# A four-layer graph network on one core: setup reordered into the first batches, first-layer window sums paired in column groups, slot sums brought to node rows by products

**Profiler page.** One profiled execution on the slowest core, in us unless ns is written; L12 is line 12 of the kernel. 1 busy time (PEld: TensorE's weight loads), 2 busy tenths in 40 slices (PEclk: granted clock), 3 DMA queues, 4 the chain that ended last, 5 costly groups with the idle time before them and its releaser, 6 DMA issues.

```text
span 1641.7 us, 76758 instructions
## 1 busy us (share of the span) xinstructions
PE 1482.3 (90%) x32002; PEld 1319.8 (80%) x32002; DVE 1296.2 (79%) x2308; ACT 472.7 (29%) x1305; POOL 895.4 (55%) x910
## 2 busy tenths in 40 slices
PE   3999999999888887899999999757899999999995
PEld 3999989998755556899989999624788888888884
DVE  8689989998799996466656666455789999999997
ACT  0122222222288884133333333232111111111110
POOL 1466766666100000577777777300777777777772
PEclk9999999999699997899999999855999999999997
DMA  4889989998100004777777777259565565655651
GB/s 146 312 307 320 316 291 318 319 325 278 47 0 0 0 0 35 199 237 240 232 222 233 232 235 240 74 212 361 158 196 180 181 202 175 198 185 180 202 175 42
DMA packets 206504, 320.23 MB, mean 195 GB/s; under 512 B 44800, under 2 KB 186368, under 8 KB 198272
## 3 DMA queue, kind: packets, MB, share of 16 engines
q1 hardware_dynamic: 176086, 311.87, 56.7%
q0 software_dynamic: 28768, 7.61, 4.1%
q10 hardware_dynamic: 1610, 0.18, 0.1%
HBM read 207.46 MB, written 112.12 MB: 195 GB/s over the span
## 4 chain that ended last, share of the span: by engine, by line
PE 48%; DMA 18%; DVE 16%; issue 10%; POOL 2%; ACT 2%; SPq 1%; DVEq 1%; ACTq 0%; POOLq 0%
PE psum L1460 33%; DMA rows<-rows,row_ring 11%; DVE room L971 7%; DMA wide_room<-edge_codes 3%; PE psum L1473 3%; POOL rows L586 2%; DMA rows<-attr 2%; PE psum L1419 2%; DVE msg L1117 2%; PE psum L1488 1%; PE psum L1493 1%; PE psum L1491 1%; PE psum L1505 1%; PE psum L1706 1%; DMA rows<-in_x,row_ring 1%
## 5 line engine op out<-in xcount | busy, mean ns | idle before, releaser
L586 POOL DMA_INDIRECT rows<-rows,row_ring x651 | 644.0, 989 | 556.3 <-issue 533.2
L1460 PE MATMUL psum<-xparts,room 128*128 128x80 bf16 x22785 | 873.6, 203 | 15.4 <-DVE masked L1049 6.1
L1460 PEld LDWEIGHTS psum<-xparts,room 128*128 128x128 bf16 x22785 | 843.2, 101 | 36.3 <-issue 29.4
L586 POOL DMA_INDIRECT rows<-in_x,row_ring x248 | 243.6, 982 | 164.3 <-issue 99.1
L1049 DVE TENSOR_TENSOR masked<-psum,in_group 128x720 f32<-128x720 f32 (+2 forms) x186 | 155.5, 836 | 121.9 <-PE psum L1460 110.5
L971 DVE TENSOR_TENSOR room<-catT,src_codes 128x1792 bf16<-128x1792 f16 x124 | 161.9, 1345 | 8.9 <-issue 8.1
L724 ACT CAST room<-psum 128x1000 bf16<-128x1000 f32 x186 | 158.0, 889 | 36.1 <-PE psum L1588 35.9
L1028 DVE TENSOR_SCALAR room<-room,block_code 128x1152 bf16<-128x1152 f16 x310 | 160.6, 521 | 3.7 <-DMA room<-edge_codes 3.5
L1473 PE MATMUL psum<-wrel_parts,wide_room 90*128 90x256 bf16 x1302 | 152.9, 273 | 0.0
L1473 PEld LDWEIGHTS psum<-wrel_parts,wide_room 90*128 90x128 bf16 x1302 | 122.3, 98 | 25.1 <-issue 11.7
L1588 PE MATMUL psum<-room 128*128 128x200 bf16 x806 | 105.4, 257 | 37.4 <-ACT room L724 26.0
(11 more groups left out here) (193 smaller groups left out, 1338.3 us busy)
## 6 DMA issues: line engine op xcount, KB each, us to landing
pick_one_hots<-room SPq DMA_DIRECT2D x62, 1440.0 KB
room<-pick_one_hots SPq DMA_DIRECT2D x62, 1120.0 KB
room<-pick_one_hots SPq DMA_DIRECT2D x62, 800.0 KB
room<-pick_one_hots SPq DMA_DIRECT2D x31, 640.0 KB
rows<-attr SPq DMA_DIRECT2D x25, 765.0 KB, 7.9
room<-edge_codes SPq DMA_DIRECT2D x62, 288.0 KB
room<-pick_one_hots SPq DMA_DIRECT2D x31, 480.0 KB
wide_room<-edge_codes SPq DMA_DIRECT2D x62, 224.0 KB
```

The source lines that it names most:

```text
L586: nc.gpsimd.indirect_dma_start(rows[:, q, t, 0:width], None, table_of(layer), bass.IndirectOffsetOnAxis(row_ring[:, q, t:t + 1], 0)).then_ ...
L1460: last = nc.tensor.matmul(picked_rows(layer, q)[:, t, :], one_hots[:, q, j, t * P:(t + 1) * P], xparts[:, j, k, :], start=j == 0 and k == ...
```

**Timings so far.**

| what | value |
| --- | --- |
| median of the runs | 1642.2 us |
| profiled execution, its own time | 1643.55 us |
| its span, mean granted TensorE clock | 1641.7 us, 0.941 |
| PE / PEld busy | 1482.3 us (90%) / 1319.8 us (80%) |
| DVE / POOL / ACT busy | 1296.2 us (79%) / 895.4 us (55%) / 472.7 us (29%) |
| layer 0: first pick matmul to last `spread` addition | 51.86 to 424.2 us |
| third batch's picks begin | 67.45 us |

**Reference program.**

```python
x = layernorm(x + L0(x))      # clip(x + segment_sum(x[src] * edge_weight * weight, dst) + x * self_loop_weight, 0, 1)
x = layernorm(x + L1(x))      # mean = segment_sum(x[src], dst) / max(count, 1); mean @ W_l.T + b_l + x @ W_r.T
x = layernorm(x + L2(x))      # m = segment_sum(edge_emb[type8] @ x[src], dst); a GRU cell of (m, x)
x = layernorm(x + L3(x))      # msg = (x[src] @ W_rel[type90]) * e, e = [x[src] Ws.T, edge_attr Ws.T, x[dst] Ws.T] @ Wa.T
                              # h_out = segment_sum(msg, dst)
```

**Modification.**

- Setup: source numbers are loaded first and their codes made first; `slot_first` comes by 1 transfer in place of 13; window bounds are taken from 62 slot codes in place of 806 windows; the integer edge lists live in the attribute tile's later stacks. The slot one-hots of all but the first two batches, layer 1's codes and `rows3` are made after the second batch of layer 0. ScalarE makes two of the three parts' steps of x.
- Attribute data: 14 stacks are loaded ahead of layer 0, then one stack a turn during layer 0, the rest after it. The scores are made in pieces of 14, 28, 24 and 37 stacks (before: 20, 24, 30 and 29): the first between the first picks, then after layer 0, before layer 2, and after layer 2's linear step.
- Layer 0's window products come two batches at a time, at output partitions 0 and 64, as layer 2's already did at 0 and 32.
- At the end of layers 0 to 2 a product with a summing matrix replaces the transpose, so VectorE copies one result; before, it copied one part and added the others.
- ScalarE clears `spread` (VectorE before); `in_group` is laid out group by group.

```diff
-PIECES = [(0, 20), (20, 44), (44, 74), (74, STACKS)]
-PIECE_BANK = [4, 4, 5, 4]
+PIECES = [(0, 14), (14, 42), (42, 66), (66, STACKS)]
+PIECE_BANK = [4, 5, 4, 4]
+EARLY = PIECES[0][1]
+LATE = PIECES[1][1]
...
-SIDE = 32
+SIDE = {0: 64, 2: 32}
...
+SUM_ROWS = [SIDE[0] + PARTS * D, PARTS * D + 1, SIDE[2] + D, 2 * D]
...
-        in_group = sb("in_group", [P, TILES, GROUPS], bf16)
+        in_group = sb("in_group", [P, GROUPS, TILES], bf16)
...
+        room = Room(attr[:].rearrange("p s e -> p (s e)")[:, EARLY * P:FULL_STACKS * P], (FULL_STACKS - EARLY) * P)
+        edge_i = {n: room.cut(TILES, i32) for n in ("dst", "src", "type8", "type90", "first")}
+        type90 = room.cut(TILES)
...
+        def summed(layer):
+            n = D + 1 if layer == 1 else D
+            return flat[:, 0:HI * n].rearrange("p (h c) -> p h c", c=n)
...
+            load_edges(edge_i["src"], "src", loaded["src"])
             load_edges(edge_i["dst"], "dst", loaded["dst"])
             sp.dma_start(edge_i["first"], a["first"].partition_broadcast(P)).then_inc(loaded["first"], 16)
-            load_edges(edge_i["src"], "src", loaded["src"])
-            for t in range(T):
-                sp.dma_start(slot_first[t * W:(t + 1) * W, :], a["first_by_tile"][t, :].partition_broadcast(W)).then_inc(loaded["first"], 16)
+            sp.dma_start(slot_first[:], a["first_by_slot"]).then_inc(loaded["first"], 16)
+            load_edges(edge_i["type90"], "edge_type_90", loaded["types"])
...
+            def end_setup():
+                save_codes(1)
+                sp.wait_ge(edges_done, 1)
...
+            def load_stack(i):
+                sp.dma_start(attr[:, bass.ds(i + EARLY, 1), :], a["attr_stacks"][:, bass.ds(i + EARLY, 1), :]).then_inc(loaded["attr"], 16)
+            def load_late_attr():
+                top, last = (WHOLE - FULL_STACKS * STACK) * D, FULL_STACKS
+                sp.dma_start(attr[:, LATE:last, :], a["attr_stacks"][:, LATE:last, :]).then_inc(loaded["attr"], 16)
+                sp.dma_start(attr[0:top, last, :], a["attr_top"]).then_inc(loaded["attr"], 16)
+                sp.dma_start(attr[top:top + D, last, 0:LAST], a["attr_tail"]).then_inc(loaded["attr"], 16)
+            def send_all():
+                for q in range(2):
+                    send(q, q)
+                for b in range(4):
+                    keep_lookup(b, b % 2)
+                    send(b + 2, b % 2)
+                end_setup()
+                with sp.Fori(0, TURNS - 3) as i:
+                    load_stack(i)
                     for q in range(2):
-                        keep_lookup(i * 2 + q, q)
-                        send(i * 2 + 2 + q, q)
+                        keep_lookup(i * 2 + (4 + q), q)
+                        send(i * 2 + (6 + q), q)
...
+            def clear_spread():
+                nc.scalar.copy(spread[:], zeros[:, 0:1].to_broadcast([P, SPREAD])).then_inc(spread_cleared, 1)
...
                 fill(1, 1)
+                if layer == 0:
+                    codes_out(1)
                 body(0, 0, 0, True, 0)
                 body(1, 1, 0, True, 1)
+                if layer == 0:
+                    take_scores(0)
+                    act.wait_ge(edges_done, 1)
+                    clear_spread()
...
+            nc.scalar.copy(x_part[0], by_group(x)).then_inc(x_split, 1)
+            act.wait_ge(x_split, 2)
+            nc.scalar.copy(x_part[1], by_group(square[:])).then_inc(x_split, 1)
...
+            dve.wait_ge(loaded["src"], 32)
+            link(V.tensor_copy(rows0[:], edge_i["src"]))
+            whole_of(src_a, SPAN, link)
+            link(V.scalar_tensor_tensor(src_code, src_a, -float(SPAN), rows0[:], ALU.mult, ALU.add))
+            dve.sem_inc(groups_ready, 1)
+            dve.wait_ge(loaded["scoring"], 32)
+            link(V.tensor_copy(wa_wide[:], waT[:].unsqueeze(2).to_broadcast([D, 3, P])))
+            link(V.tensor_copy(ws_rows[:].rearrange("i g k o -> i (g k) o"), ws[:].unsqueeze(1).to_broadcast([D, ROW_GROUPS * 2, D])))
+            dve.sem_inc(wide_ready, 1)
...
+            V.tensor_reduce(sum_parts[:], ident[:].rearrange("p (g c) -> p c g", c=D), AX.X, ALU.add)
+            V.tensor_copy(sum_all[:, D:D + 1], ident[:, PARTS * D:PARTS * D + 1])
+            V.tensor_reduce(sum_all[:, 0:D], ident[:, 0:PARTS * D].rearrange("p (g c) -> p c g", c=D), AX.X, ALU.add)
...
-            link(V.tensor_tensor(window, dst_f[:], starts, ALU.subtract))
-            V.tensor_reduce(bounds[:, 0:1], window, AX.X, ALU.max)
-            V.tensor_reduce(bounds[:, 1:2], window, AX.X, ALU.min)
...
+            V.tensor_reduce(bounds[0:SLOTS, 0:1], slot_code[:], AX.X, ALU.max)
+            V.tensor_reduce(bounds[0:SLOTS, 1:2], slot_code[:], AX.X, ALU.min)
...
+            dve.wait_ge(x_split, 1)
+            V.tensor_tensor(by_group(square[:]), by_group(x), x_part[0], ALU.subtract).then_inc(x_split, 1)
+            empty("bounds", lambda b: V.tensor_copy(far[:], b[0:1, 0:1]))
+            dve.sem_inc(far_ready, 1)
             is_far = dve.alloc_register("is_far_dve")
             dve.reg_load(is_far, far[0:1, 0:1])
-            whole_of(src_hi, P)
-            def by_batch(t):
-                return t.rearrange("p (b t) -> p b t", t=T)
-            V.memset(codes1[:, :, :, T:2 * DUOS], 0.0)
-            V.scalar_tensor_tensor(codes1[:, :, 0, 0:T], by_batch(src_hi), -float(P), by_batch(rows0[:]), ALU.mult, ALU.add)
-            link(V.scalar_tensor_tensor(codes1[:, :, 1, 0:T], by_batch(src_hi), float(W), by_batch(offset), ALU.mult, ALU.add))
-            dve.wait_ge(loaded["types"], 64)
-            V.tensor_copy(type8[:], edge_i["type8"])
-            V.scalar_tensor_tensor(typed_slot[:], edge_i["type8"], float(W), offset, ALU.mult, ALU.add)
-            V.scalar_tensor_tensor(rows3[:], rows0[:], float(RELS), edge_i["type90"], ALU.mult, ALU.add)
-            link(V.tensor_copy(type90, edge_i["type90"]))
-            dve.sem_inc(types_ready, 1)
-            V.tensor_tensor(gate_b[:, 0:2 * D], b_ih[:, 0:2 * D], b_hh[:, 0:2 * D], ALU.add)
-            V.tensor_copy(gate_b[:, 2 * D:3 * D], b_ih[:, 2 * D:3 * D])
-            link(V.tensor_copy(gate_b[:, 3 * D:4 * D], b_hh[:, 2 * D:3 * D]))
-            dve.wait_ge(filled, fill_no["codes1_1"] + 1)
             dve.wait_ge(loaded["w"], 32)
             dve.wait_ge(x_loaded, 32)
             dve.sem_inc(edges_ready, 1)
+            dve.wait_ge(loaded["types"], 64)
+            link(V.tensor_copy(type90, edge_i["type90"]))
+            dve.sem_inc(types_ready, 1)
+            dve.wait_ge(x_split, 3)
+            link(V.tensor_tensor(x_part[2], by_group(square[:]), x_part[1], ALU.subtract))
+            def slots_of_edges(lo, hi, link):
+                for k in range(W):
+                    last = V.tensor_scalar(onehot8[:, k, lo:hi], offset[:, lo:hi], float(k), None, ALU.is_equal)
+                link(last)
+                dve.sem_inc(slots_known, 1)
+            def codes_of_edges(link):
+                whole_of(src_hi, P, link)
+                by_batch = [t.rearrange("p (b t) -> p b t", t=T) for t in (src_hi, rows0[:], offset)]
+                V.memset(codes1[:, :, :, T:2 * DUOS], 0.0)
+                V.scalar_tensor_tensor(codes1[:, :, 0, 0:T], by_batch[0], -float(P), by_batch[1], ALU.mult, ALU.add)
+                V.scalar_tensor_tensor(codes1[:, :, 1, 0:T], by_batch[0], float(W), by_batch[2], ALU.mult, ALU.add)
+                V.scalar_tensor_tensor(typed_slot[:], edge_i["type8"], float(W), offset, ALU.mult, ALU.add)
+            def last_of_setup(link):
+                V.scalar_tensor_tensor(rows3[:], rows0[:], float(RELS), edge_i["type90"], ALU.mult, ALU.add)
+                dve.wait_ge(loaded["weights"], 16 * WEIGHTS)
+                V.tensor_tensor(gate_b[:, 0:2 * D], b_ih[:, 0:2 * D], b_hh[:, 0:2 * D], ALU.add)
+                V.tensor_copy(gate_b[:, 2 * D:3 * D], b_ih[:, 2 * D:3 * D])
+                link(V.tensor_copy(gate_b[:, 3 * D:4 * D], b_hh[:, 2 * D:3 * D]))
+                dve.sem_inc(edges_done, 1)
...
-                back = turned(c)
-                near_link(V.tensor_copy(by_bank(agg[:]), back[:, :, :, 0:D]))
-                if layer == 2:
-                    near_link(V.tensor_tensor(by_bank(agg[:]), by_bank(agg[:]), back[:, :, :, SIDE:SIDE + D], ALU.add))
-                if layer < 2:
-                    for k in range(1, PARTS):
-                        near_link(V.tensor_tensor(by_bank(agg[:]), by_bank(agg[:]), back[:, :, :, k * D:(k + 1) * D], ALU.add))
+                if layer < 3:
+                    near_link(V.tensor_copy(agg[:], summed(layer)[:, :, 0:D]))
...
-                                    in_group[:, tiles_of(b, first), :].unsqueeze(2).to_broadcast([P, n, D, GROUPS]),
+                                    in_group[:, :, tiles_of(b, first)].rearrange("p a t -> p t a").unsqueeze(2).to_broadcast([P, n, D, GROUPS]),
...
+                        if before >= 4 and q == 0:
```

(46 more changed lines are left out.)

**Outcome.** New time over old: 1.0133, so slower.

The changed kernel takes 1663.6 us (median of 4 runs, 1663.5 to 1668.2) against 1642.4 us before: a ratio of 1.0133, 95% interval 1.0115 to 1.0150. The profiled execution took 1663.64 us, its span is 1661.9 us.

What follows compares the result with a forecast made beforehand. VectorE and TensorE setup until about 52 us, then TensorE in layer 0, VectorE and DMA close behind. 1642 - 18 (setup) - 7 (layer 0's turn) - 5 (layer ends) + 1 (scores): about 1613 us, between 1602 and 1626.

Steps and rivals of the forecast that it cites:

- The step that failed: Ends of layers 0 to 2: VectorE loses two additions of 1.17 us and the clear of 2.76 us, about 5 us.
- The dropped clear: Layer ends: VectorE loses the clear of 2.76 us, on the path only ahead of layer 1; within about 5 us.
- The prediction's own way to a slower kernel: 186 masks each 0.3 us slower, VectorE bound in layers 0 and 3, some 37 us lost: 1650 us; slower 0.03.
- The setup: Before layer 0's picks: first picks some 24 us sooner, 5 to 6 us given back in waiting, net gain 18 us.
- The paired window products: Layer 0's turn: two batches side by side save about 0.35 us a turn, 10 us over 30 turns, counted as 7.
- The layer ends besides: Behind layer 2's linear step: 37 stacks of scores, 16 us, fit almost under the gates, costing 1 us.

**Why the prediction was wrong.**

It forecast 1613 us (1602 to 1626) and a faster kernel with a chance of 0.95; the change made it slower, 1663.6 against 1642.4 us.

**The main cause is a term that was left out: the sum products.** The step that failed counted, at the layer ends, only what VectorE no longer does (two additions, together 1.17 us, at the ends of layers 0 and 1, and the clear of 2.76 us: about 5 us) and took the product on TensorE to cost what the transpose had cost. A product of 25 blocks in fp32 takes 50 instructions and 10.85 us; 25 transposes took 2.90 us. VectorE waited 29.9 us in all for the three layers' products; its waits for transposes at all four layer ends had come to 9.1 us. Put alone into the kernel before, the products made it 1662.6 us, 21.0 us more than 1641.6, of which its trace shows 18.5 us at the three layer ends; with transposes and additions put back alone, the changed kernel took 1638.6 us in place of 1663.6.

The price could be read ahead: in the kernel before, the attribute scores, also fp32 products with 128 columns loaded, showed 48 instructions in 10.25 us, 0.214 us each, and 50 of them make 10.7 us. The prediction used that very row for the scores and not for the layer ends.
The dropped clear shows no gain at layer 0's end of the changed kernel. Behind the sum products TensorE still had 28 stacks of scores to make, until 437.5 us, and before 441 us VectorE waited 2.6 us for layer 1's first products on TensorE. From layer 0's last addition to layer 1's first it is 30.5 us there, against 30.8 us with the products alone put into the kernel before, where VectorE still clears. No run has the clear on ScalarE alone.

The Trainium skill, page "FP8 and Floating Point Precision", section "TensorE Precision Notes", says that a true fp32 product makes four passes through the array; "TensorE: Matmul & The Clock Gate", section "Terms", calls the transpose mode four times faster for fp32. The traces agree nearly in time: 10.85 against 2.90 us, with 48 rows and a granted clock of 0.50 in both, is 3.7 times. How many passes a product makes no run shows; the traces have two instructions a block for the product and one for the transpose.

**The second cause was named, and taken for too unlikely.** The prediction's own way to a slower kernel was that the mask's stride costs 0.3 us a mask and 37 us in all, with a chance of 0.03 for slower. The stride cost more a mask, 1452 against 907 ns in the most frequent form, and less in the end: with the old layout alone put back the changed kernel took 1651.1 us, 12.6 less, since other waits stood close behind: with the mask fast again VectorE waited 15.6 us for source codes in layer 0 and 14.5 us for broadcast codes in layer 3. It was not enough by itself to make the change slower: with the slow mask and the transposes back the kernel took 1638.6 us. The cost was the same for the two steps that were tried: with 26 bytes between the five elements in place of 1612 the mask took 1453 ns.

The Trainium skill, "Vector Engine (DVE) Microarchitecture Reference", section "5.2 Measured stream behaviour on trn2", has a port stream at full rate only over runs of at least two adjacent 4-byte words from an 8-byte boundary, with 1.73 against 1.054 ns a column where one source hops every element, 1.64 times. The page measured 4-byte streams; `in_group` is bf16, so this is a neighbouring case, and the mask comes near it with 1.60 times.

**The setup was right, as far as it went.** Net 18 us were forecast for the new order, with 24 us sooner at the first picks and 5 to 6 us given back behind the second batch. The first mask came 24.9 us sooner, the seventh 19.7 us; with the old mask layout, whose one-hots take longer to make, and transposes both back, 22.4 and 16.2 us. The forecast counted on this lead to last; it did not, as the next point shows.

**The paired window products brought nothing that shows.** 7 us were forecast from TensorE's 0.35 us a turn. The pair does take 0.42 us, as one did. But with the transposes and the old mask layout both back TensorE executed 7191 instructions between 100 and 380 us where it had executed 7357 before, and the lead of 16.2 us at layer 0's seventh mask had shrunk to 12.0 us at the layer's end: VectorE waited 16.1 us for source codes, TensorE 12.8 us for look-ups. The prediction named the DMA at 95% and took off 3 of 10 us for it; it should have asked which wait comes next when TensorE has less to do. No run has the pairing alone, so what it is worth by itself stays open. Whether the added transfer of a stack in each turn delays the codes, or the same transfers merely stand closer together, no run here tells apart.

**The layer ends besides.** 1 us was forecast as the cost of 37 stacks of scores behind layer 2's linear step; in the changed trace the products of node rows and W_rel for layer 3 begin 17.2 us behind that step, in the trace of before 14.8 us, so it cost 2.4 us.

With the transposes and the old mask layout both back the kernel takes 1626.0 us, 16.7 us under before. Layer 0's end accounts for 12.0 us of it in the traces; 3.8 us come from layer 1 and 2.8 us from layer 2, where nothing was edited, so the whole 16.7 us cannot be put down to setup, pairing and clear.

**What to carry to other kernels.**

When a transpose is replaced by a product that also sums, price the product by an fp32 product of the same trace that runs at the same granted clock, not by the transpose it replaces: here 0.43 against 0.12 us a block, on a path where VectorE waits for it, to save additions of 0.6 us each. A new layout has two sides: making the mask got cheaper (five one-hots from 5.8 to 2.6 us, once), reading it dearer by 0.54 us in each of the 93 masks of the most frequent form. And a possible loss that is large and easy to read off a row, as the mask's was, deserves more than a 3% chance.

**What was not expected of the hardware.**

The same VectorE instructions of layer 1's loop ran at three speeds in these kernels: VectorE idles once a turn for 0.29 us in the kernel before, 0.39 us in the changed one, and 0.16 us where transposes and additions were back; the layer's stretch takes 188.5, 191.3 and 184.6 us. Eight small writes outside the loop, five of them ahead of it, with nothing else changed, took it from 0.39 to 0.16 us and the kernel from 1663.6 to 1657.8 us. Whether the number, the place or the timing of the instructions sets the gap stays open; differences below some 7 us between two versions of this kernel should not be put down to what was edited before this gap has been looked at.
